# GRU plus ternary FFN on one core: token squares of five groups as three bf16 parts, rows written in two pairs, last tile reordered

### What is the reference?

```python
def cell(h, x):                                   # B = 128 rows, T = 32 steps, D = 256
    i_r, i_z, i_n = split(x @ W_ih + b_ih); h_r, h_z, h_n = split(h @ W_hh + b_hh)
    r = sigmoid(i_r + h_r); z = sigmoid(i_z + h_z)
    n = tanh(i_n + r * h_n)
    return (1 - z) * n + z * h
s = scan(cell, cond, x over 32 steps)             # one state per step
gate, up = split(s @ ternary(w_gate_up).T)        # H = 1024 each
h = silu(gate) * up                               # 128 x 32 tokens, 1024 wide
inv = rsqrt(mean(h * h, over H) + eps)            # "token squares" are the sums of h * h
out = x + inv * (h @ ternary(w_proj).T)
```

### What was edited?

For groups 0 to 4 the sum of squares is split into three bf16 parts (ScalarE copies, VectorE subtracts, twice), and S sums the parts with twelve bf16 matmuls in place of four f32 ones. On TensorE G1, S and the input product n go ahead of the transpose at s = 0, leaving U1 alone behind it. `rows_out` is done in two pairs, the second in the next step ahead of `candidate`. In groups 0 to 4 GpSimd adds the square of tile 7 before it makes its low part. In the last group both halves of tile 7 go ahead of D5, ScalarE squares them, GpSimd makes the low part of tile 6 and VectorE adds the square of tile 6.

```diff
-PE_BEFORE = [["C6", "G0", "in", "C7", "S", "U0"], ["G2", "U2", "in", "D0"],
+PE_BEFORE = [["C6", "G0", "in", "C7", "U0", "G1", "S", "n"], ["G2", "U2", "in", "D0"],
-PE_AFTER = [["n", "G1", "U1"], ["n", "G3", "U3", "D1"], ["n", "G5", "U5", "D3"], ["n", "D5"]]
+PE_AFTER = [["U1"], ["n", "G3", "U3", "D1"], ["n", "G5", "U5", "D3"], ["n", "D5"]]
+PE_ONSET = [["G0", "in", "U0"], ["n", "G1", "U1"]]          # step 8, as before
-          "U5", "D3", "G6", "U6", "D4", "Ga", "Ua", "D5", "Gb", "Ub", "Ta", "T6", "Tb", "D6", "Da", "Db"]
+          "U5", "D3", "G6", "U6", "D4", "Ga", "Ua", "Gb", "Ub", "D5", "T6", "Ta", "Tb", "D6", "Da", "Db"]
...
+        def in_limbs(G):
+            return G <= NG - 4
+        limbs = [q[:, 0, :] for q in (q_mean, q_kept, q_scale)]
...
             def tile(G, j):
...
+                if j == HT - 1 and in_limbs(G):
+                    add_square(G, j)
+                    low_part(G, j)
+                    return
+                low_part(G, j)
+                if j and not (G == NG - 1 and j == HT - 2):
+                    add_square(G, j)
...
+            def last_square(half):                                     # ScalarE
+                nc.scalar.activation(hid_sq[:, 1, cols], hid[:, 1, cols], ACT.Square).then_inc(sq_last, 1)
+            def first_limb(G):
+                act.wait_ge(sq_added, 7 * (G + 1))
+                nc.scalar.copy(limbs[0], sq_sum[:]).then_inc(limb_1, 1)
+            def second_limb(G):
+                act.wait_ge(rest_1, G + 1)
+                nc.scalar.copy(limbs[1], sq_sum[:]).then_inc(limb_2, 1)
...
                 n_gate(t)
+                if G and s == 0:
+                    first_limb(G - 1)
                 if t < T - 1:
                     seed_n(t + 1)
...
                 silu_part(G, 7 if s == 3 else 2 * s)
+                if G and s == 0:
+                    second_limb(G - 1)
                 state_hi(t)
...
+            def first_rest(G):                                         # VectorE
+                nc.vector.tensor_tensor(sq_sum[:], sq_sum[:], limbs[0], ALU.subtract).then_inc(rest_1, 1)
+            def third_limb(G):
+                nc.vector.tensor_tensor(limbs[2], sq_sum[:], limbs[1], ALU.subtract).then_inc(limb_3, 1)
...
                     hidden(G, 2 * s - 1)
+                if G and s == 1:
+                    rows_out(G - 1, (2, 3))
                 candidate(t)
                 new_state(t)
+                if G and s == 0:
+                    first_rest(G - 1)
...
                 gated(G, 2 * s)
+                if G and s == 0:
+                    third_limb(G - 1)
...
                 if G and s == 0:
-                    rows_out(G - 1)
+                    rows_out(G - 1, (0, 1))
...
-            nc.vector.tensor_tensor(hid_lo[:, j % RING], hid[:, j % 2], f32(hid_hi[:, j % RING]),
-                                    ALU.subtract).then_inc(hid_lo_ok, 1)
             last_gated("a")
             last_hidden("a")
-            last_square("a")
             last_gated("b")
             last_hidden("b")
-            last_square("b")
+            nc.vector.tensor_tensor(sq_sum[:], sq_sum[:], hid_sq[:, 0], ALU.add).then_inc(sq_added, 1)
...
             def token_squares(G):
                 for s in range(GS):
-                    mm = pe.matmul(ps_sq[:, s:s + 1], sq_sum[:, s * P:(s + 1) * P], ones[:], start=True, stop=True)
+                    for i, part in enumerate(parts):
+                        mm = pe.matmul(ps_sq[:, s:s + 1], part[:, s * P:(s + 1) * P], one,
+                                       start=i == 0, stop=i == len(parts) - 1)
```

More of the change, by code:

```diff
@@ L82, in gru_ffn @@
         ones = sb("ones", [P, 1])
+        ones_b = sb("ones_b", [P, 1], BF16)
         table = sb("table", [P, 1])
@@ L154, in gru_ffn @@
         sq_added, sq_last = sem("sq_added"), sem("sq_last")
+        limb_1, limb_2, limb_3, rest_1 = (sem(n) for n in ("limb_1", "limb_2", "limb_3", "rest_1"))
         down, sq_tok, ms_ok, inv_ok, o_half, o_ok, stored = (
@@ L273, in _ @@
                 nc.gpsimd.memset(block_ones, 1.0).then_inc(consts, 1)
+            pool.wait_ge(consts, 5)
+            nc.gpsimd.memset(ones_b[:], 1.0).then_inc(consts, 1)
             for t in range(2, LEAD + 2):
@@ L279, in _, with low_part, add_square @@
                                         ALU.subtract).then_inc(x_lo_early, 1)
-            def tile(G, j):
[L282 to L285, removed]
-                                            ALU.subtract).then_inc(hid_lo_ok, 1)
[L288 to L293, removed]
+            def low_part(G, j):
+                pool.wait_ge(hid_hi_ok, 8 * G + j + 1)
+                nc.gpsimd.tensor_tensor(hid_lo[:, j % RING], hid[:, j % 2], f32(hid_hi[:, j % RING]),
+                                        ALU.subtract).then_inc(hid_lo_ok, 1)
+            def add_square(G, j):
+                pool.wait_ge(hid_sq_ok, 8 * G + j + 1)
+                if j > 1:
+                    pool.wait_ge(sq_added, 7 * G + j - 1)
+                nc.gpsimd.tensor_tensor(sq_sum[:], sq_sum[:], hid_sq[:, j % 2],
+                                        ALU.add).then_inc(sq_added, 1)
+            def tile(G, j):
+                if j == HT - 1 and in_limbs(G):
[5 more added lines that the diff above has]
+                    add_square(G, j)
             def finish(G):
@@ L373, in last_silu @@
                 nc.scalar.activation(sg[:, 1, cols], gate_to, ACT.Sigmoid).then_inc(sg_ok, 1)
+            def last_square(half):
+                cols = last_tile(half)[0]
+                act.wait_ge(sq_added, (HT - 1) * NG - 2)
+                nc.scalar.activation(hid_sq[:, 1, cols], hid[:, 1, cols], ACT.Square).then_inc(sq_last, 1)
             def last_hi(half):
@@ L378, in last_hi @@
                 nc.scalar.copy(hid_hi[:, RING - 1, cols], hid[:, 1, cols]).then_inc(hid_hi_ok, 1)
+            def first_limb(G):
+                act.wait_ge(sq_added, 7 * (G + 1))
+                if G:
+                    act.wait_ge(sq_tok, G)
+                else:
+                    act.wait_ge(q_scale_ok, NU)
+                nc.scalar.copy(limbs[0], sq_sum[:]).then_inc(limb_1, 1)
+            def second_limb(G):
+                act.wait_ge(rest_1, G + 1)
+                if not G:
+                    act.wait_ge(q_signed_ok, NU)
+                nc.scalar.copy(limbs[1], sq_sum[:]).then_inc(limb_2, 1)
             def q_abs_of(u):
@@ L497, in _ @@
             last_hi("a")
+            last_square("a")
             last_hi("b")
+            last_square("b")
         @block.vector
@@ L550, in mean_square, with rows_out @@
                                         ALU.add).then_inc(ms_ok, 1)
-            def rows_out(G):
+            def rows_out(G, steps=range(GS)):
                 dve.wait_ge(down, G + 1)
@@ L557, in rows_out @@
                     dve.wait_ge(stored, 16 * G)
-                for s in range(GS):
+                for s in steps:
                     if G == NG - 1 and s == 2:
@@ L565, in rows_out @@
                         last.then_inc(o_half, 1)
-                last.then_inc(o_ok, 1)
+                if s == GS - 1:
+                    last.then_inc(o_ok, 1)
             def last_gated(half):
@@ L579, in last_hidden @@
                 nc.vector.tensor_tensor(hid[:, 1, cols], gsg[:, 1, cols], up_from, ALU.mult).then_inc(hid_ok, 1)
[L581 to L586, removed]
             def last_lo(half):
@@ L590, in last_lo @@
                 dve.wait_ge(hid_hi_ok, n)
+                dve.wait_ge(hid_lo_ok, HT * NG - 1)
                 nc.vector.tensor_tensor(hid_lo[:, RING - 1, cols], hid[:, 1, cols], f32(hid_hi[:, RING - 1, cols]),
                                         ALU.subtract).then_inc(hid_lo_ok, 1)
+            def first_rest(G):
+                dve.wait_ge(limb_1, G + 1)
+                nc.vector.tensor_tensor(sq_sum[:], sq_sum[:], limbs[0], ALU.subtract).then_inc(rest_1, 1)
+            def third_limb(G):
+                dve.wait_ge(limb_2, G + 1)
+                dve.wait_ge(rest_1, G + 1)
+                nc.vector.tensor_tensor(limbs[2], sq_sum[:], limbs[1], ALU.subtract).then_inc(limb_3, 1)
             def scales(u):
@@ L707, in _ @@
                         rows_out(G - 1)
-            j = HT - 2
-            dve.wait_ge(hid_hi_ok, HT * NG - 1)
-            dve.wait_ge(hid_lo_ok, HT * NG - 2)
-            nc.vector.tensor_tensor(hid_lo[:, j % RING], hid[:, j % 2], f32(hid_hi[:, j % RING]),
-                                    ALU.subtract).then_inc(hid_lo_ok, 1)
             last_gated("a")
             last_hidden("a")
-            last_square("a")
             last_gated("b")
             last_hidden("b")
-            last_square("b")
+            dve.wait_ge(sq_added, 7 * NG - 2)
+            dve.wait_ge(hid_sq_ok, HT * NG - 1)
+            nc.vector.tensor_tensor(sq_sum[:], sq_sum[:], hid_sq[:, 0], ALU.add).then_inc(sq_added, 1)
             last_lo("a")
@@ L840, in token_squares @@
             def token_squares(G):
```

(19 more changed lines are left out.)

### Where does the old version spend its time?

How to read it: one execution, slowest core, us unless ns; L and a number is a source line. 1 busy time by engine, 2 the same in 40 slices (tenths; PEclk the granted TensorE clock), 3 DMA queues, 4 the chain that set the end, 5 groups by cost and what they waited for, 6 DMA issues and landing times.

```text
span 356.6 us, 5450 instructions
## 1 busy us (share of the span) xinstructions
PE 345.9 (97%) x2031; PEld 299.3 (84%) x2031; DVE 229.6 (64%) x438; ACT 212.8 (60%) x408; POOL 171.4 (48%) x144
## 2 busy tenths in 40 slices
PE   8999999899899999999999999999999999999995
PEld 4789888688788888888898888888888888898894
DVE  7688886978648454765547545775656546644655
ACT  4776676776736666366556556466565556655650
POOL 1112221166444448355363456445462556789881
PEclk9999999999999999999999999999999999999997
DMA  6990000017001000040001000010001000010101
GB/s 236 375 408 15 2 1 2 0 52 302 1 2 59 0 3 1 33 146 1 2 0 61 0 0 2 0 62 1 2 0 59 2 0 2 1 59 2 59 3 59
DMA packets 5570, 17.92 MB, mean 50 GB/s; under 512 B 420, under 2 KB 2084, under 8 KB 5032
## 3 DMA queue, kind: packets, MB, share of 16 engines
q1 hardware_dynamic: 5544, 17.58, 12.9%
HBM read 13.38 MB, written 4.19 MB: 49 GB/s over the span
## 4 chain that ended last, share of the span: by engine, by line
PE 75%; DVE 12%; ACT 6%; issue 3%; DMA 2%; SPq 1%; DVEq 0%
PE ps_ffn L799 26%; PE ps_out L834 15%; PE ps_rz L730 6%; PE ps_rz L731 6%; PE ps_rz L735 6%; PE ps_n L730 3%; PE ps_n L731 3%; PE ps_n L735 3%; PE ps_t L792 2%; DMA x_ring<-in_L_ffn_w_gate_up_dram 2%; DVE work L534 2%; PE ps_rz L799 2%; PE ps_t L845 2%; DVE q_keep L603 1%; DVE o_st L601 1%
## 5 line engine op out<-in xcount | busy, mean ns | idle before, releaser
L285 POOL TENSOR_TENSOR hid_lo<-work,hid_hi 128x512 fp32r<-128x512 f32 x62 | 81.2, 1310 | 116.8 <-ACT hid_hi L352 116.7
L799 PE MATMUL ps_ffn<-st_hi,wguT 128*128 128x512 f32 x236 | 93.5, 396 | 2.0 <-DVE work L534 2.0
L799 PE MATMUL ps_ffn<-st_lo,wguT 128*128 128x512 f32 x236 | 92.6, 393 | 0.0
L292 POOL TENSOR_TENSOR sq_sum<-sq_sum,work 128x512 f32<-128x512 f32 x55 | 73.0, 1327 | 0.5 <-ACT work L364 0.5
L534 DVE TENSOR_TENSOR work<-work,ps_ffn 128x512 f32<-128x512 f32 x55 | 37.7, 685 | 36.2 <-ACT work L348 35.5
L799 PEld LDWEIGHTS ps_ffn<-st_hi,wguT 128*128 128x128 f32 x236 | 44.4, 188 | 11.2 <-DVE work L534 3.7
L799 PEld LDWEIGHTS ps_ffn<-st_lo,wguT 128*128 128x128 f32 x236 | 44.4, 188 | 7.4
L544 DVE TENSOR_TENSOR work<-work,ps_ffn 128x512 f32<-128x512 f32 x63 | 43.2, 686 | 8.5 <-PE ps_ffn L799 6.9
L352 ACT CAST hid_hi<-work 128x512 fp32r<-128x512 f32 x63 | 38.8, 616 | 15.3 <-DVE work L544 15.3
L834 PEld LDWEIGHTS ps_out<-wpT,hid_hi 128*128 128x128 f32 x252 | 37.2, 189 | 4.5 <-DVE o_st L561 1.0
L834 PE MATMUL ps_out<-wpT,hid_hi 128*128 128x256 f32 x252 | 40.5, 283 | 0.1
(11 more groups left out here) (166 smaller groups left out, 683.7 us busy)
## 6 DMA issues: line engine op xcount, KB each, us to landing
out_dram<-o_st SPq DMA_DIRECT2D x7, 512.0 KB, 2.6
xT_all<-in_x_dram SPq DMA_DIRECT2D x1, 3072.0 KB, 17.4
x_ring<-in_x_dram SPq DMA_DIRECT2D x1, 3072.0 KB, 9.8
x_ring<-in_L_ffn_w_gate_up_dram SPq DMA_DIRECT2D x4, 512.0 KB, 9.6
x_ring<-in_L_ffn_w_proj_dram SPq DMA_DIRECT2D x2, 512.0 KB, 10.2
x_ring<-in_x_dram SPq DMA_DIRECT2D x1, 1024.0 KB, 5.4
work<-in_L_cond_W_ih_dram SPq DMA_DIRECT2D x2, 384.0 KB, 4.0
work<-in_L_cond_W_hh_dram SPq DMA_DIRECT2D x2, 384.0 KB, 5.6
```

What stands on the lines that cost most here:

```text
L285: nc.gpsimd.tensor_tensor(hid_lo[:, j % RING], hid[:, j % 2], f32(hid_hi[:, j % RING]), ALU.subtract).then_inc(hid_lo_ok, 1)
L292: nc.gpsimd.tensor_tensor(sq_sum[:], sq_sum[:], hid_sq[:, j % 2], ALU.add).then_inc(sq_added, 1)
L799: mm = pe.matmul(bank, w, group_state(part, G, k), start=(k == 0 and i == 0), stop=(k == KD - 1 and i == 1))
```

### How fast was the old version?

| | before |
|---|---|
| time, median of 3 | 358.15 us (357.76 to 359.1) |
| profiled execution: its time, its span | 358.36 us, 356.6 us |
| TensorE matmul busy | 345.9 us (97%) |
| VectorE, ScalarE, GpSimd busy | 229.6 (64%), 212.8 (60%), 171.4 (48%) us |
| granted TensorE clock, mean | 0.993 |
| chain that ended last: PE, DVE, ACT | 75%, 12%, 6% |
| TensorE's waits for the multiply at L534 | 2.0 us in 4 waits |
| its wait for the square at L585 (last tile) | 0.9 us in 1 wait |

### What was predicted before the run?

TensorE, busy 97% of the span, was taken as the bound: 358.15 - 2.0 (squares) + 4.0 (new waits) - 0.1 (tail) gave about 360.1 us, range 357.0 to 362.2 us.

### Faster or slower?

Run time went up by 0.59%.

The changed kernel takes 360.91 us (median of 9 runs, 360.37 to 361.8), the kernel before in the same series 358.84 us (9 runs, 357.76 to 360.65). The ratio is 1.0059, 95% interval 1.0042 to 1.0076: slower, by 2.1 us.

What follows compares the result with a forecast made beforehand.

Steps and rivals of the forecast that it cites:

- The gain of the bf16 squares: S on TensorE: bf16 parts in place of f32 gain 0.4 us in each of five groups, 2.0 us together.
- The f32 sum: S on TensorE before the change: eight f32 records were said to take 0.95 us together.
- The bf16 sum: S on TensorE after the change: twelve bf16 matmuls were estimated to take 0.55 us.
- That the squares would not wait for the split: Ahead of S: split and hand-overs end about 0.5 us before TensorE has done U0 and G1, so no wait.
- The new wait at the second transpose: Transpose of s = 1: TensorE waits about 0.8 us, partly at U2 for the bank, five times: 4.0 us lost.
- The chain from the first transpose to the new state: Second sigmoid, its multiplies, second pair of rows, then candidate to new state: 8.1 us after the s = 0 transpose.
- TensorE's own path between the transposes: From s = 0 to s = 1, with G1 and n moved ahead: TensorE reaches the second transpose after 7.3 us.
- The tail: Last group: the 0.9 us wait for a square becomes one for tile 6's sum; 0.1 us gained at most.

### Why was the prediction right, and where its steps were off?

**The main cause.** The changed kernel is 2.1 us slower because writing a group's last two output rows between the hidden tile and the next step's `candidate` on VectorE delays the state of that step, and TensorE, which in the new order has two products fewer between the two transposes, then waits for it. With only these rows moved back the kernel took 358.19 us, ratio 0.9985 instead of 1.0059: the pairs cost 0.74%, 2.7 us. The same pairs in the old order cost nothing (0.9994). The trace shows the mechanism directly: the state is ready 0.06 us ahead of its transpose with the pairs, 0.55 us ahead without them. A smaller cost is the new order itself, 0.3 us a group. Order and pairs together cost about 3.8 us, and the bf16 squares give 2.1 us back.

**The gain of the bf16 squares**, put at 0.4 us a group and 2.0 us in all, came out at 2.1 us (taking the split out of the changed kernel raised it from 1.0059 to 1.0119), but by two errors that offset each other in part. The f32 sum was read as 0.95 us, which runs to the modelled end of its last record; from its first record to the start of the next product it holds TensorE for 0.81 us. The bf16 sum was estimated at 0.55 us and takes 0.30 us. The work so fell by 0.5 us a group, 2.3 us in all with the wait of the next paragraph taken off; 0.3 us of that went to the time outside the span, which the prediction did not have. Twelve bf16 matmuls start 25 ns apart, where eight f32 records take 0.81 us, 101 ns each on average. The Trainium skill, TensorE: Matmul & The Clock Gate, section Back-to-back issue gap, states a floor of about 25 ns for matmuls of few columns; the trace agrees for bf16 (147.23 and 147.26 us for the first two, 147.51 us for the last). The f32 pace is far above it.

**That the squares would not wait for the split**, with about 0.5 us to spare, held in four of the five groups. In the second TensorE stood 0.23 us ahead of them. There the third part was done at 146.97 us and the squares began 0.26 us later; in the third to fifth group the part was done 0.36 us ahead of the squares, in the first 0.99 us. The split begins behind the new state, and VectorE had become slower there: the state was ready 3.1 us after `r_hn` began in the kernel before, 3.3 us in the third group of the changed kernel (182.47 to 185.77 us) and 3.6 us in the second (141.20 to 144.83 us). In the second group GpSimd, which now adds the square of tile 7 ahead of its low part, stood idle for 0.49 us before this addition; the trace puts that down to GpSimd's own addition before it, and the square had been ready since 139.82 us. VectorE's two operations beside GpSimd's end just behind them (the rows stand in the last section). That GpSimd's later end made the state late is read from these rows; no run took it away.

**The new wait at the second transpose**, put at 0.8 us of TensorE time five times, 4.0 us, was right as a mechanism, and the sum was close: new order, pairs and tail without the split came to 1.0119, and the tail alone to 1.0013, so order and pairs cost about 1.06%, 3.8 us. The chain from the first transpose to the new state was reckoned at 8.1 us and the interval came out at 7.95 us. But less than half of the loss is waiting for the state at that transpose. TensorE's own path between the transposes, reckoned at 7.3 us, measures 7.67 us when the state is early: the bank of U2 comes late, as the prediction said of a part of the wait (its first matmul follows the last by 0.36 us instead of 0.23 us), and the products restart behind that wait and behind the transpose (about 0.1 us each). This part of the loss, 0.3 us in each group, stays when the rows are written whole: with f32 squares, new order and tail the ratio was 1.0042, 1.5 us. The pairs then add 0.77%. In the trace they add 0.3 us at the second transpose and 0.1 us at the third (10.09 us apart instead of 9.99 us), 2.0 us in five groups; the timed 2.8 us are not clear of that, as each of the two ratios has an interval of 0.2% to either side.

**The tail**, put at 0.1 us of gain at most, measured as no difference (1.0013, interval 0.9996 to 1.0029). TensorE's one wait there only went from 0.9 to 0.7 us, from a square to the sum that VectorE now adds.

**What the sum hid.** Predicted 360.1 us from a time before of 358.15 us; measured 360.91 us against 358.84 us in the same series. The distance forecast, 1.95 us, is close to the distance measured, 2.1 us; what is left of the difference lies in the time of the kernel before. That it is so close is in part luck: the price of the two sums of squares was off on both sides, and the wait for the state was put too large by about what the order costs by itself.

### What carries over to other kernels?

When work of the bounding engine is moved from behind a hand-over to ahead of it, count what is left between this hand-over and the next against the chain that the other engines run from it; here the move took 1.1 us from a slack of 1.6 us, and 0.87 us of VectorE work put into that same chain used up the rest. Look at the chain with the slack of the new order, not of the old. Put free-standing work where the engine already waits for something else (here the 0.92 us before the second sigmoid), not behind it. Splitting the f32 operand of a partition sum with one column into three bf16 parts can make it cheaper on TensorE, 0.30 us against 0.81 us with three times as many matmuls, if ScalarE and VectorE have room for the split (two copies of 0.6 us, two subtractions of 0.7 us). Idle time of the weight loads is not idle time of TensorE: look whether the next matmul came at its usual pace.

### What did the runs show of the hardware?

Matmuls of one column started every 25 ns with bf16 weights, whose loads are recorded at 95 to 96 ns, and every 101 ns on average with f32 weights (four matmuls, recorded as eight, in 0.81 us), whose loads are recorded at 188 to 192 ns: the pace changed by four, the records by two. The Trainium skill, TensorE: Matmul & The Clock Gate, section Weight-path perf modes — Fast Weight Load (FWL) and DoubleRow, says that the fast load is on for 128 weights of a type other than FP32 and gives about 2x as measured; the records agree with the factor, the spacing of the matmuls shows more. No run here turned the fast load off.

VectorE's operations with both inputs in SBUF stretch beside GpSimd's. DVE and POOL of the changed kernel, 141 to 158 us:

```profile
141.65 0.42 DVE L551 TENSOR_TENSOR n_pre<-r_hn,ps_n 128x256 f32<-128x256 f32 x1
141.99 0.95 DVE L554 TENSOR_TENSOR zh<-rz,h_nat 128x256 f32<-128x256 f32 x1
143.04 1.33 DVE L560 SCALAR_TENSOR_TENSOR zm_n<-rz,n_act 128x256 f32<-128x256 f32 x1
...
154.77 0.42 DVE L554 TENSOR_TENSOR zh<-rz,h_nat 128x256 f32<-128x256 f32 x1
155.34 0.43 DVE L560 SCALAR_TENSOR_TENSOR zm_n<-rz,n_act 128x256 f32<-128x256 f32 x1
...
141.37 1.29 POOL L301 TENSOR_TENSOR sq_sum<-sq_sum,work 128x512 f32<-128x512 f32 x1 [0.49 <-POOL sq_sum L301]
142.62 1.47 POOL L294 TENSOR_TENSOR hid_lo<-work,hid_hi 128x512 fp32r<-128x512 f32 x1
```

The first of these rows reads one input from PSUM and is not slowed, though GpSimd is at work. One step later, with GpSimd idle for the whole of both, `zh` and `zm_n` took 0.42 and 0.43 us. Here the first ends within 0.3 us of the end of GpSimd's first operation, and the second within 0.3 us of the end of its second. The Trainium skill, SBUF — State Buffer, section Who interferes with whom, states that a VectorE instruction with two SBUF inputs contends with a GpSimd instruction that reads SBUF. These rows agree with it; no run here took GpSimd's work away to prove it.

The granted clock of TensorE fell from 1.00 to 0.50 (of 2.4 and 1.2 GHz) in the last microseconds of some executions and not of others: D6, Da and Db took 3.13 us at the lower level, and 1.75 us in the profiled execution of the changed kernel with all four rows written at s = 0, whose clock stayed at 1.00 until 355 us. In all of them TensorE had stood 0.7 to 0.9 us ahead of the squares and then made sixteen recorded f32 matmuls of one column. The mean clock of the kernel before lay anywhere from 0.988 to 1.000 in its executions. Two profiled spans of such kernels can thus differ by about 1 us at their end though nothing in the kernels differs; only the timed series decides below that.
